# Mamba tower on one Trainium2 core: conv taps in a row behind the scan, and TensorE's projections ahead of its state sums

## Chip, cores and metric

The kernel runs on one core of a Trainium2 chip. The metric is the device time of one execution in microseconds; the time of the kernel before is the median of three runs. Engines are named as in the profile: PE is TensorE, DVE VectorE, ACT ScalarE, POOL GpSimd, SP the engine that issues most DMAs.

## What is computed

The input has 16 sequences of 375 frames with 128 features. A token layer (a window of 5 frames, ReLU, an affine normalisation) makes 371 tokens of width 256. A two-directional Mamba block follows, and then a mixture of 64 experts with 4 chosen for each token. Only the Mamba block concerns the change. For each direction it computes

```python
xz = einsum("bld,ed->ble", rmsnorm(x), inproj); xc, z = split(xz, 2)
xc = silu(causal_conv(xc, convw, convb))           # 4 taps along the tokens
xdbl = einsum("ble,fe->blf", xc, xproj)
dt = softplus(einsum("blr,er->ble", xdbl[..., :R], dtw) + dtb)
h = exp(dt * A) * h + (dt * xc) * B                # per channel e and state n, along the tokens
y = sum_n h * C + xc * Dp
out = einsum("ble,de->bld", y * silu(z), outproj)
```

with E = 512 channels, 16 states and R = 64; both directions' results are normalised and added.

## The kernel before

The program has two halves: `tower` (token layer and Mamba block) and `experts`. The tower works through 32 *units*, one for each sequence and direction; a loop turn (`Fori`) holds two units, called the first and the second unit of a turn, and the program's first and last unit stand outside the loop. A unit has 32 *steps* (SS). A step handles one state n for half of the channels (two blocks of 128, MC = 2): steps 0 to 15 the first half, 16 to 31 the second. While unit u is scanned, the projections, the conv, the softplus and, in every second unit, the tokens of a later unit are prepared beside it. Each engine has a program of its own, written out by step, and engines meet only in semaphores; the order on an engine is the order of the code.

What a step s does for the state:

- ACT, `decay` (L631): two exponentials into PSUM tile da, one of two buffers. It is issued one step ahead and waits for the scan two states before. `copy_b` (L641) copies a row of B for an even state into b_ps.
- DVE, `drive` (L852, even states) or POOL, `drive` (L983, odd states): dbx = dtx * B. DVE issues the drive of state s + 1 in odd step s.
- DVE, `scan` (L869): hs = the recurrence along 742 columns.
- POOL, `weigh` (L993): pr = hs * C, one step later. This is the product meant in the prediction. There are four buffers each of dbx, hs and pr.
- PE, `add_state` (L471): adds pr into y_ps by two matmuls with the identity, two steps later.
- DVE, `gate` (L876): at steps 2 and 18 it multiplies the 16 summed states by silu(z). add_state of the next half waits for it.

What is prepared for the next unit, and at which step:

- PE `inproj` (L442) for x blocks 0 to 3 at steps 0, 2, 4, 6 (table F_X) and z blocks at 24 to 27; `outproj` (L489, L491) of the unit before at 8, 9, 12; `xproj` (L451) at 11; `dtproj` (L460) at 14 to 17; in every second unit `tokens` (L422, L423) at 19, 20, 22 and `tokens_t` (L432) at 28, 29. All write the one PSUM tile `misc`, so each waits (`fill`) until the last content is taken.
- ACT `take_x` (L556) copies an x block from misc to xc with the last tap's weight, at steps 1, 3, 5, 7, behind the decay of that step; `silu` (L572, L575, with table loads) at step 8; softplus at 15 to 23.
- DVE `convolve` (L814) adds the other three taps, at steps 1, 3, 5, 7. Tap 0 waits for take_x (semaphore xa_done), taps 1 and 2 for the tap before (semaphore conv); misc is free for the next projection when all three are done. In unit 0's preparation (`PROLOGUE`), which runs ahead of everything, no scan stands between them.
- DVE `limit` (L819), a clamp of 1484 columns in SBUF, at step 21, behind `take_tokens` (L777) in every second unit.

Before the change DVE's odd step is: tap 0, drive, tap 1, scan, tap 2. PE's step s is: add_state of state s - 2, then outproj, then the projections of `prepare`.

Of the kernel before, what the change touches and what calls it, by code (L numbers as in the profile page):

```python
# [24 lines left out]
EC = E // 128  # L25
NS = 16
R = 64
TAPS = 4
# [18 lines left out]
F_X, F_OUT, F_XP, F_DT = [0, 2, 4, 6], [(8, 9), (12,)], 11, [14, 15, 16, 17]  # L47
# [42 lines left out]
def tower(nc, t, h2_dram, x_dram, rows_dram):  # L90
# [7 lines left out]
    with ctx:  # L98
# [135 lines left out]
        def at(u, s):  # L234

            return (u, s) if 0 <= s < SS else (after(u, s // SS), s % SS)
# [9 lines left out]
        PROLOGUE = (0, -1)  # L246
# [160 lines left out]
        def _(pe):  # L407
# [55 lines left out]
            def add_state(u, s):  # L463
                p, n, d = s // NS, s % NS, u[1] % 2
                if n == 0:

                    if later(due := cnt(u, 2, p)):
                        pe.wait_ge(y2_done, due)
                pe.wait_ge(p_done, cnt(u, SS, s + 1))
                for m in range(MC):  # L470
                    mm = nc.tensor.matmul(y_ps[:, m, 0:L], ident[:, :], pr[s % NP][:, m, 0:L],  # L471
                                          start=(n == 0), stop=(n == NS - 1))
                mm.then_inc(sum_done, 1)
                if n in N_SKIP:
                    m = N_SKIP.index(n)
                    nc.tensor.matmul(y_ps[:, m, 0:L], skip[d][:, MC * p + m, :], xc[d][:, MC * p + m, :], start=False, stop=False)
# [18 lines left out]
            def prepare(u, step):  # L495
                for m in range(EC):
                    if step == F_X[m]:
                        inproj(u, m)
                    if step == F_Z[m]:
                        inproj(u, EC + m)  # L500
                    if step == F_DT[m]:
                        dtproj(u, m)
                if step == F_XP:
                    xproj(u)
                if u[1] % 2 == 0:
                    for j in range(3):
                        if step == F_TOK[j // 2][j % 2]:
                            tokens(u, batch(u, 1, 1), j)
                    for c in range(2):
                        if step == F_TT[c]:  # L510
                            tokens_t(u, batch(u, 1, 1), c)

            def unit(u, before=True, own=True, nxt=True):
                for step in range(SS if own else F_OUT[1][0] + 1):
                    at_u, s = at(u, step - 2)
                    if own if at_u == u else before:
                        add_state(at_u, s)
                    for j in range(3):
                        if before and step == F_OUT[j // 2][j % 2]:
                            outproj(u, j)  # L520
                    if nxt:
                        prepare(u, step)

            pe.wait_ge(setup_done, 1)
            for j in range(3):
# [235 lines left out]
        def _(dve):  # L761
# [114 lines left out]
                nc.vector.tensor_tensor(y2[:, MC * p:MC * p + MC, :], y_ps[:, :, 0:L], sz[d][:, MC * p:MC * p + MC, :], ALU.mult).then_inc(y2_done, 1)  # L876

            def prepare(u, step):
                if u[1] % 2 == 0:
                    q = batch(u, 1, 1)  # L880
                    for j in range(2):
                        if step == T_TAKE[j]:
                            take_tokens(u, q, j)
                        if step == T_SHIFT[j]:
                            shift_tokens(u, q, j)
                    if step == T_TOKV:
                        tokens(u, q)
                if step == T_LIMIT:
                    limit(u)
                if step == T_BIG_V:  # L890
                    log1p_big(u)
                if step == T_SMALL:
                    log1p_small(u)
                if step == T_ADD:
                    add_dt(u)
                if step == T_DTX:
                    form_dtx(u)

            def taps(u, step, k):
                for m in range(EC):  # L900
                    if step == F_X[m] + 1:
                        convolve(u, m, k)

            def unit(u, before=True, own=True, nxt=True):
                for step in range(SS if own else T_GATE + 1):
                    if before and step == T_GATE:
                        gate(after(u, -1), 1)
                    if own and step == T_GATE + NS:
                        gate(u, 0)
                    if nxt:  # L910
                        taps(u, step, 0)
                    at_u, s = at(u, step + 1)
                    if s % 2 == 0 and (own if at_u == u else nxt):
                        drive(at_u, s)
                    if nxt:
                        taps(u, step, 1)
                    if own:
                        scan(u, step)
                    if nxt:
                        taps(u, step, 2)  # L920
                        prepare(u, step)

            for x in da:
# [35 lines left out]
                shift_tokens(PROLOGUE, 0, j)  # L959
            tokens(PROLOGUE, 0)  # L960
            for step in range(SS):
                for k in range(TAPS - 1):
                    taps(PROLOGUE, step, k)
                prepare(PROLOGUE, step)
            drive((0, 0), 0)
            unit((0, 0), before=False)
# [800 lines left out]
```

## Time and profile before

| | |
|---|---|
| median of three runs | 4315.09 us (4314.34 to 4323.29) |
| profiled execution, its own time | 4321.6 us |
| its span | 4319.7 us |
| busy: POOL / DVE / PE / ACT | 3286.2 / 3258.1 / 3103.6 / 2393.8 us |
| share of the span: POOL / DVE / PE / ACT | 76% / 75% / 72% / 55% |
| mean granted clock of PE | 0.87 |

The scan half takes the first 3600 us or so, the expert half the rest. No engine is busy throughout, so the page's groups are read for the idle time that stands ahead of them and for what ended it; the timeline of a unit then shows the order of the waits. In a timeline row the numbers are start, duration, and at the end the idle time of the engine before it with what ended it. Rows of the same kind are merged (x2).

### The profile page before, as it was taken

How to read it: one execution, taken by the hardware profiler on the slowest of the kernel's cores; microseconds unless marked ns; L12 is line 12 of the kernel's file. 1: busy time of each engine (PE TensorE's matmuls, PEld its weight loads, DVE VectorE, ACT ScalarE, POOL GpSimd, SP SyncE). 2: the span in 40 equal slices, each digit the busy share in tenths (PEclk: the TensorE clock that was granted, in tenths of full speed). 3: DMA queues.
4: the chain of work that ended last, by engine and by line, in shares of the span. 5: the costliest groups of instructions: out<-in, count | busy, mean ns of one | idle time of the engine just before them, and what ended most of it. 6: DMA issues, size and time to landing. Idle time of an engine off the chain costs nothing. (4 is left out here: it accounts for less than half of the span.)

```text
span 4319.7 us, 51719 instructions
## 1 busy us (share of the span) xinstructions
PE 3103.6 (72%) x10332; PEld 1841.0 (43%) x10332; DVE 3258.1 (75%) x4225; ACT 2393.8 (55%) x4671; POOL 3286.2 (76%) x2057
## 2 busy tenths in 40 slices
PE   2677777777777777777777777777777774445987
PEld 1344434443444344444444444444444442334775
DVE  1578787878787878787878787878787885886566
ACT  0566565656565656565655655656565662113765
POOL 3488788878887888788878888888888895664376
PEclk8788989889988998899889988998889897556999
DMA  1233334343333343333333433333333333624898
GB/s 55 93 133 116 133 113 140 113 137 115 132 118 135 113 134 119 132 113 133 119 133 113 139 113 132 120 133 113 133 119 133 114 132 113 234 92 141 256 325 292
DMA packets 234154, 591.77 MB, mean 137 GB/s; under 512 B 21569, under 2 KB 147282, under 8 KB 233682
## 3 DMA queue, kind: packets, MB, share of 16 engines
q1 hardware_dynamic: 215890, 540.58, 36.2%
q0 software_dynamic: 18048, 49.31, 3.5%
q14 instruction: 202, 1.65, 0.1%
q8 instruction: 14, 0.23, 0.0%
HBM read 518.45 MB, written 104.77 MB: 144 GB/s over the span
## 5 line engine op out<-in xcount | busy, mean ns | idle before, releaser
L993 POOL TENSOR_TENSOR pr<-hs,grp 128x742 f32<-128x742 f32 x1024 | 1860.1, 1827 | 606.4 <-DVE hs L869 605.1
L471 PE MATMUL y_ps<-pr,ident 128*128 128x371 f32 x4096 | 1657.2, 539 | 478.1 <-POOL pr L993 345.9
L869 DVE TENSOR_TENSOR_SCAN hs<-da,dbx 128x744 f32<-128x744 f32 x1024 | 1715.4, 1693 | 206.2 <-ACT da L631 104.1
L631 ACT ACTIVATE da<-dt,neg_a 128x370 f32<-128x370 f32 x2048 | 1084.2, 562 | 858.6 <-DVE hs L869 849.8
L471 PEld LDWEIGHTS y_ps<-pr,ident 128*128 128x128 f32 x4096 | 825.1, 212 | 1169.5 <-POOL pr L993 592.8
L983 POOL TENSOR_TENSOR dbx<-dtx,grp 128x742 f32<-128x742 f32 x512 | 860.5, 1681 | 54.8 <-DVE dtx L841 54.8
L442 PE MATMUL misc<-u_t,w_in 128*128 128x371 f32 x1024 | 443.8, 562 | 251.8 <-DVE xc L814 150.8
L852 DVE TENSOR_TENSOR dbx<-dtx,b_ps 128x742 f32<-128x742 f32 x512 | 465.7, 910 | 44.3 <-ACT b_ps L641 44.3
L814 DVE SCALAR_TENSOR_TENSOR xc<-misc,vec,xc 128x368 f32<-128x368 f32 (+2 forms) x384 | 227.3, 592 | 334.3 <-ACT xc L556 334.0
L641 ACT ACTIVATE b_ps<-grp 128x371 f32<-128x371 f32 x512 | 243.4, 475 | 333.1 <-DVE dbx L852 294.8
L442 PEld LDWEIGHTS misc<-u_t,w_in 128*128 128x128 f32 x1024 | 213.1, 220 | 468.4 <-DVE xc L814 192.0
L1707 POOL DMA_INDIRECT h_all<-y_dram,taken x188 | 188.2, 1001 | 175.0 <-SPq L1323 105.8
L1695 POOL DMA_INDIRECT x_dram<-hn_all,pos x188 | 184.0, 979 | 83.8 <-issue 56.3
L422 PE MATMUL misc<-tokw,x_t 128*128 128x256 f32 (+1 forms) x510 | 142.7, 435 | 89.1 <-DVEq L956 68.5
L491 PE MATMUL misc<-w_out,y 128*128 128x256 f32 (+1 forms) x768 | 191.2, 394 | 0.0
L1418 PE MATMUL up_ps<-hn_t,h_all 128*128 128x128 f32 x1008 | 165.5, 287 | 34.5 <-ACT h_all L1493 21.5
L422 PEld LDWEIGHTS misc<-tokw,x_t 128*128 128x128 f32 (+1 forms) x510 | 111.1, 221 | 130.3 <-DVEq L956 68.5
L491 PEld LDWEIGHTS misc<-w_out,y 128*128 128x128 f32 (+1 forms) x768 | 151.1, 197 | 26.4
L1418 PEld LDWEIGHTS up_ps<-hn_t,h_all 128*128 128x128 f32 x1008 | 133.2, 192 | 58.0 <-DVE hn_t L1639 38.4
L1426 PE MATMUL dn_ps<-h_all,at 128*128 128x256 f32 x504 | 151.4, 382 | 0.7 <-ACT at L1474 0.5
L556 ACT ACTIVATE xc<-misc,vec 128x371 f32<-128x371 f32 x128 | 83.4, 652 | 111.8 <-PE misc L442 111.2
L460 PE MATMUL misc<-xp,w_r 128*128 128x371 f32 x256 | 111.3, 516 | 39.6 <-ACT spm L595 39.0
(147 smaller groups left out, 3432.7 us busy)
## 6 DMA issues: line engine op xcount, KB each, us to landing
grp<-rows_dram SPq DMA_DIRECT2D x512, 742.0 KB, 4.0
x_dram<-in_zeros SPq DMA_DIRECT2D x15, 2176.0 KB, 11.7
h_all<-x_dram SPq DMA_DIRECT2D x84, 384.0 KB, 5.5
y_dram<-h_all SPq DMA_DIRECT2D x84, 384.0 KB
w_all<-in_experts SPq DMA_DIRECT2D x8, 2048.0 KB, 20.9
h_all<-h_dram SPq DMA_DIRECT2D x46, 128.0 KB
out<-h_all SPq DMA_DIRECT2D x46, 128.0 KB
h_all<-h_dram SPq DMA_DIRECT2D x3, 1536.0 KB, 7.1
```

Source lines behind the costliest of these rows:

```text
L422: nc.tensor.matmul(out, x_t[:, t0 + c:t0 + c + n], tokw[:, c, :], start=(c == 0), stop=False)
L442: mm = nc.tensor.matmul(misc[:, 0:L], w_in[d][:, c, m * 128:(m + 1) * 128], u_t[:, c, :], start=(c == 0), stop=(c == 1))
L471: mm = nc.tensor.matmul(y_ps[:, m, 0:L], ident[:, :], pr[s % NP][:, m, 0:L], start=(n == 0), stop=(n == NS - 1))
L491: mm = nc.tensor.matmul(out, y2[:, m, t0:t0 + n], w_out[d][:, m, :], start=False, stop=(m == EC - 1))
L631: a = nc.scalar.activation(da[s % NA][:, m * LP + 1:m * LP + L], dt_[d][:, MC * p + m, 1 - d:L - d], ACT.Exp, scale=neg_a[d][:, MC * p + m ...
L641: nc.scalar.activation(b_ps[:, 0:L], grp[g % NG][:, 2, :], ACT.Copy).then_inc(b_copied, 1)
L814: nc.vector.scalar_tensor_tensor(x, misc[:, of[0]:of[1]], vec[d][:, m, k:k + 1], x, ALU.mult, ALU.add).then_inc(conv, 1)
L852: nc.vector.tensor_tensor(dbx[s % NX][:, :, d:d + L], dtx[d][:, MC * p:MC * p + MC, :], b_ps[:, None, 0:L].to_broadcast([128, MC, L]), ALU ...
L869: nc.vector.tensor_tensor_scan(o, a, b, 0.0, ALU.mult, ALU.add).then_inc(h_done, 1)
L983: nc.gpsimd.tensor_tensor(dbx[s % NX][:, :, d:d + L], dtx[d][:, MC * p:MC * p + MC, :], grp[g % NG][:, 3, None, :].to_broadcast([128, MC, ...
L993: nc.gpsimd.tensor_tensor(pr[s % NP][:, :, 0:L], hs[s % NH][:, :, d:d + L], grp[g % NG][:, s % 2, None, :].to_broadcast([128, MC, L]), ALU ...
L1418: mm = nc.tensor.matmul(up_ps[p][:, 0:128], wx[k % DEEP][:, c * HX:(c + 1) * HX], xs_t[k % DEEP][:, c, :], start=(c == 0), stop=(c == 1))
```

## The change

On DVE the three taps of an x block no longer stand apart around drive and scan; they come one behind the other at the end of the odd step, in `prepare`. On PE the state sum of a step goes behind that step's out projection and `prepare`. No instruction is added or removed.

```diff
 # PE
             def unit(u, before=True, own=True, nxt=True):
                 for step in range(SS if own else F_OUT[1][0] + 1):
-                    at_u, s = at(u, step - 2)
-                    if own if at_u == u else before:
-                        add_state(at_u, s)
                     for j in range(3):
                         if before and step == F_OUT[j // 2][j % 2]:
                             outproj(u, j)
                     if nxt:
                         prepare(u, step)
+                    at_u, s = at(u, step - 2)
+                    if own if at_u == u else before:
+                        add_state(at_u, s)
 # DVE
             def prepare(u, step):
+                for m in range(EC):
+                    if step == F_X[m] + 1:
+                        for k in range(TAPS - 1):
+                            convolve(u, m, k)
...
-            def taps(u, step, k):
-                for m in range(EC):
-                    if step == F_X[m] + 1:
-                        convolve(u, m, k)
...
-                    if nxt:
-                        taps(u, step, 0)
                     at_u, s = at(u, step + 1)
                     if s % 2 == 0 and (own if at_u == u else nxt):
                         drive(at_u, s)
-                    if nxt:
-                        taps(u, step, 1)
                     if own:
                         scan(u, step)
                     if nxt:
-                        taps(u, step, 2)
                         prepare(u, step)
```

DVE in the loop's first unit, from the scan of step 4 on, before. L814 are the taps, L852 the drive, L869 the scan; register instructions that carry a wait stand as rows of their own.

```order
L869 SCALAR_TENSOR_TENSOR hs<-da,dbx 128x744 [waits p_done,da_done]
L808 REGISTER_ALU
L814 SCALAR_TENSOR_TENSOR xc<-misc,vec,xc 128x368 [waits xa_done]
L848 REGISTER_ALU
L852 TENSOR_TENSOR dbx<-dtx,b_ps 128x2x371 [waits h_done,b_copied]
L810 REGISTER_ALU
L814 SCALAR_TENSOR_TENSOR xc<-misc,vec,xc 128x369 [waits conv]
L861 REGISTER_ALU [waits dbx_p]
L869 SCALAR_TENSOR_TENSOR hs<-da,dbx 128x744 [waits p_done,da_done]
L810 REGISTER_ALU
L814 SCALAR_TENSOR_TENSOR xc<-misc,vec,xc 128x370 [waits conv]
```

The same place in the changed program:

```order
L869 SCALAR_TENSOR_TENSOR hs<-da,dbx 128x744 [waits p_done,da_done]
L848 REGISTER_ALU
L852 TENSOR_TENSOR dbx<-dtx,b_ps 128x2x371 [waits h_done,b_copied]
L861 REGISTER_ALU [waits dbx_p]
L869 SCALAR_TENSOR_TENSOR hs<-da,dbx 128x744 [waits p_done,da_done]
L808 REGISTER_ALU
L814 SCALAR_TENSOR_TENSOR xc<-misc,vec,xc 128x368 [waits xa_done]
L810 REGISTER_ALU
L814 SCALAR_TENSOR_TENSOR xc<-misc,vec,xc 128x369 [waits conv]
L810 REGISTER_ALU
L814 SCALAR_TENSOR_TENSOR xc<-misc,vec,xc 128x370 [waits conv]
```

The wait for xa_done has moved behind the drive and the odd scan, and the two waits for conv now follow each other directly.

PE in the same unit, steps 4 and the start of 5, before. L471 is add_state, L442 the projection.

```order
L469 REGISTER_ALU
L471 MATMUL y_ps<-pr,ident 128x371 [waits p_done]
L471 MATMUL y_ps<-pr,ident 128x371
L411 REGISTER_ALU
L442 MATMUL misc<-u_t,w_in 128x371 [waits conv]
L442 MATMUL misc<-u_t,w_in 128x371
L469 REGISTER_ALU
L471 MATMUL y_ps<-pr,ident 128x371 [waits p_done]
```

The same place in the changed program:

```order
L411 REGISTER_ALU
L442 MATMUL misc<-u_t,w_in 128x371 [waits conv]
L442 MATMUL misc<-u_t,w_in 128x371
L469 REGISTER_ALU
L471 MATMUL y_ps<-pr,ident 128x371 [waits p_done]
L471 MATMUL y_ps<-pr,ident 128x371
L469 REGISTER_ALU
L471 MATMUL y_ps<-pr,ident 128x371 [waits p_done]
```

The projection with its wait for conv stands ahead of the sum of state 2 instead of behind it.

PE in the same unit, steps 16 and 17, before. L460 is dtproj.

```order
L471 MATMUL y_ps<-pr,ident 128x371 [waits p_done]
L471 MATMUL y_ps<-pr,ident 128x371
L411 REGISTER_ALU
L460 MATMUL misc<-xp,w_r 128x371 [waits dt_taken]
L469 REGISTER_ALU
L471 MATMUL y_ps<-pr,ident 128x371 [waits p_done]
L471 MATMUL y_ps<-pr,ident 128x371
L411 REGISTER_ALU
L460 MATMUL misc<-xp,w_r 128x371 [waits dt_taken]
```

The same place in the changed program:

```order
L460 MATMUL misc<-xp,w_r 128x371 [waits dt_taken]
L469 REGISTER_ALU
L471 MATMUL y_ps<-pr,ident 128x371 [waits p_done]
L471 MATMUL y_ps<-pr,ident 128x371
L411 REGISTER_ALU
L460 MATMUL misc<-xp,w_r 128x371 [waits dt_taken]
L469 REGISTER_ALU
L471 MATMUL y_ps<-pr,ident 128x371 [waits p_done]
L471 MATMUL y_ps<-pr,ident 128x371
```

The last sum of the first half (state 15), for which the gate of step 18 waits, now stands behind the fourth dt projection.

## Rows read from the trace of the kernel before

**Rows 1.** The costliest groups of the page (columns: busy, mean of one, idle before).
```profile
L993 POOL TENSOR_TENSOR pr<-hs,grp 128x742 f32<-128x742 f32 x1024 | 1860.1, 1827 | 606.4 <-DVE hs L869 605.1
...
L814 DVE SCALAR_TENSOR_TENSOR xc<-misc,vec,xc 128x368 f32<-128x368 f32 (+2 forms) x384 | 227.3, 592 | 334.3 <-ACT xc L556 334.0
```

**Rows 2.** Windows (length; busy PE, PEld, DVE, ACT, POOL; clock): loop turn, steps 0-7, 11-31.
```profile
2007.69:2226.00 218.31, 165.47 (x472) 92.48 (x471) 174.09 (x147) 131.50 (x243) 179.15 (x105) 0.90 0.36 125
2003.91:2034.52 30.61, 20.84 (x53) 11.06 (x52) 21.41 (x23) 12.16 (x23) 20.50 (x14) 0.89 0.56 194
2047.00:2107.00 60.00, 46.00 (x121) 24.40 (x119) 55.15 (x37) 39.65 (x79) 57.18 (x33) 0.86 0.32 115
```

**Rows 3.** Timeline of DVE, first unit of a turn, steps 0 to 10.
```profile
2003.91 1.71 DVE L869 TENSOR_TENSOR_SCAN hs<-da,dbx 128x744 f32<-128x744 f32 x1 [1.40 <-issue]
...
2032.66 0.60 DVE L814 SCALAR_TENSOR_TENSOR xc<-misc,vec,xc 128x368 f32<-128x368 f32 x1 [1.71 <-ACT xc L556]
2033.18 0.92 DVE L852 TENSOR_TENSOR dbx<-dtx,b_ps 128x742 f32<-128x742 f32 x1
2034.01 0.59 DVE L814 SCALAR_TENSOR_TENSOR xc<-misc,vec,xc 128x369 f32<-128x369 f32 x1
2034.52 1.69 DVE L869 TENSOR_TENSOR_SCAN hs<-da,dbx 128x744 f32<-128x744 f32 x1
2036.14 0.57 DVE L814 SCALAR_TENSOR_TENSOR xc<-misc,vec,xc 128x370 f32<-128x370 f32 x1
...
2043.81 1.71 DVE L869 TENSOR_TENSOR_SCAN hs<-da,dbx 128x744 f32<-128x744 f32 x1 [3.05 <-ACT da L631]
```

**Rows 4.** Timeline of ACT, same unit: two copies, and the decay behind SiLU.
```profile
2017.20 0.66 ACT L556 ACTIVATE xc<-misc,vec 128x371 f32<-128x371 f32 x1 [1.91 <-PE misc L442]
...
2024.60 0.64 ACT L556 ACTIVATE xc<-misc,vec 128x371 f32<-128x371 f32 x1
...
2042.71 1.06 ACT L631 ACTIVATE da<-dt,neg_a 128x370 f32<-128x370 f32 x2
```

**Rows 5.** Timeline of PE, same unit: add_state of state 0, the third projection.
```profile
2012.72 2.12 PE L471 MATMUL y_ps<-pr,ident 128*128 128x371 f32 x4 [4.05 <-DVE y L876]
...
2022.00 1.52 PE L442 MATMUL misc<-u_t,w_in 128*128 128x371 f32 x4 [2.35 <-DVE xc L814]
```

**Rows 6.** Timeline of DVE in the prologue: the second row of taps.
```profile
105.03 1.88 DVE L814 SCALAR_TENSOR_TENSOR xc<-misc,vec,xc 128x368 f32<-128x368 f32 x3 [3.63 <-ACT xc L556]
```

**Rows 7.** Timeline of DVE: scans 0 and 7, the program's first unit and a turn's second.
```profile
151.09 1.71 DVE L869 TENSOR_TENSOR_SCAN hs<-da,dbx 128x744 f32<-128x744 f32 x1
...
179.12 1.69 DVE L869 TENSOR_TENSOR_SCAN hs<-da,dbx 128x744 f32<-128x744 f32 x1
...
2106.21 3.29 DVE L869 TENSOR_TENSOR_SCAN hs<-da,dbx 128x744 f32<-128x744 f32 x2
...
2140.18 1.70 DVE L869 TENSOR_TENSOR_SCAN hs<-da,dbx 128x744 f32<-128x744 f32 x1
```

**Rows 8.** Timeline of PE, first unit: add_state of state 15, the fourth dt projection.
```profile
2061.66 1.41 PE L471 MATMUL y_ps<-pr,ident 128*128 128x371 f32 x4
...
2062.95 0.89 PE L460 MATMUL misc<-xp,w_r 128*128 128x371 f32 x2
```

**Rows 9.** Timeline of DVE: gate, scan 21 and clamp, first unit; tokens, second.
```profile
2063.20 0.93 DVE L876 TENSOR_TENSOR y<-y_ps,sz 128x742 f32<-128x742 f32 x1 [1.52 <-PE y_ps L471]
...
2072.69 1.71 DVE L869 TENSOR_TENSOR_SCAN hs<-da,dbx 128x744 f32<-128x744 f32 x1 [2.10 <-POOL dbx L983]
2074.31 5.32 DVE L819 TENSOR_SCALAR spm<-spm 128x1484 f32<-128x1484 f32 x1
...
2186.79 0.70 DVE L777 SCALAR_TENSOR_TENSOR misc<-misc,tok_rows 128x512 f32<-128x512 f32 x1 [5.69 <-PE misc L423]
```

**Rows 10.** Timeline of POOL: the product behind the clamp, first and second unit.
```profile
2081.33 3.20 POOL L993 TENSOR_TENSOR pr<-hs,grp 128x742 f32<-128x742 f32 x1 [2.48 <-DVE hs L869]
...
2190.01 1.76 POOL L993 TENSOR_TENSOR pr<-hs,grp 128x742 f32<-128x742 f32 x1 [3.96 <-DVE hs L869]
```

More of the change, by code:

```diff
@@ L961, in _ @@
             for step in range(SS):
-                for k in range(TAPS - 1):
-                    taps(PROLOGUE, step, k)
                 prepare(PROLOGUE, step)
```

## The prediction

> **What bounds the kernel now.** I began with the costliest groups. GpSimd's product L993 has the most busy time (1860 us) and sat idle 606 us before it, nearly all for VectorE's scan; VectorE's conv tap L814 is cheap (592 ns) but cost VectorE 334 us of idle time, all for the copy L556 on ScalarE [rows 1]. So GpSimd waits for VectorE, and VectorE waits at the taps. The windows say where. Over one batch element (two units, 218.31 us) GpSimd is busy 179.15 us, VectorE 174.09, TensorE 165.47. In the stretch with the taps (30.61 us) both are busy only some two thirds (21.41 and 20.50), while from step 10 or so GpSimd works 57.18 of 60.00 us [rows 2]. There are two regimes: a late one that GpSimd sets, and an early one, steps 0 to 9, in which nothing is full and a chain of waits sets the pace.
>
> VectorE's timeline shows the chain. Before a first tap VectorE stands idle 1.71 us, counted from the end of the even scan ahead of it [rows 3]. The copy that it waits for comes on ScalarE behind the decay of the state two later, and that decay waits for that same even scan: the copy at 2024.60 itself waits for nothing else [rows 4]. In the second pair it is worse: ScalarE waits 1.91 us for TensorE there [rows 4], since the projection stood behind add_state of state 0, which had to wait 4.05 us for VectorE's gate [rows 5].
>
> **The change, part by part.**
>
> *Taps behind the scan.* At an odd step VectorE now does drive, scan, then three taps. The copy is ready about 1.71 us after the even scan; drive and scan fill 0.83 (2033.18 to 2034.01) and 1.62 us (2034.52 to 2036.14), 2.45 together [rows 3]. The copy is early by 0.74 us and the wait goes. What is late next is VectorE itself. A pair of steps then takes two scans, a drive and a row.
>
> *Three taps in a row* each wait for the one before, which the scan and the drive hid so far. The prologue has such rows: 1.88 us for three [rows 6]. Instructions overlap by 0.07 us (2034.52 + 1.69 against 2036.14), so a row takes 1.81 us of VectorE's time; apart, they took 0.52 (2032.66 to 2033.18), 0.51 and 0.5 [rows 3]. The row thus adds 0.28 us, four times a unit; I take the prologue's price, as it is the same row of instructions, and it is inside the sum below. The Trainium skill (VectorE: DVE Perf Modes, "The DRAIN you can't avoid") measured that a semaphore after each of a row of copies costs nothing extra. Here the trace does not agree (1.88 against 1.5 to 1.6); by the rule 0.28 x 3 x 31, some 26 us, would be gained besides.
>
> *The projection ahead of add_state* takes the gate out of the second pair's chain: the projection waits only for the row of taps before it (2.35 us idle, then 1.52 us of work [rows 5]). add_state s is now behind it, up to a row later, but GpSimd needs that state's buffer back only four states on, over 8 us; I cost this at nothing.
>
> *Sum for a unit.* From scan 0 to scan 7 the new order has seven scans (7 x 1.62 = 11.34), four drives (3.32), one gate (0.83, taken as long as a drive) and three rows (5.43): 20.92 us. Before, it took 2034.52 - 2003.91 = 30.61 us in the first unit of a loop turn [rows 3], and 2140.18 - 2107.82 = 32.36 in the second, where scan 0 is the later of the two scans that begin at 2106.21; in the first unit of the program 179.12 - 151.09 = 28.03, with no gate [rows 7]. Gains: 9.7, 11.4 and 7.9 us. GpSimd has two products and a drive per pair, at most 3 x 1.83 = 5.5 us [rows 1], VectorE now 3.24 + 0.83 + 1.81 = 5.88: VectorE sets the pace, so GpSimd does not swallow the gain. ScalarE carries it over the seam: the decay of state 9 waits only for scan 7, SiLU with its table loads follows, then the decay of state 10 (2042.71), and scan 10 starts right behind (2043.81, after an idle 3.05 us) [rows 3, 4]. So scan 10 moves as far as scan 7, and what lies behind is GpSimd's regime, shifted whole.
>
> *The dt projections* come ahead of add_state too, and this goes against us. The gate of step 18 waits for add_state 15, which started at 2061.66 and now stands behind the fourth dt projection, at 2062.95; that one waits for ScalarE [rows 8]. It can start at 2062.95 + 0.89 less an overlap, 2.0 to 2.2 us later. VectorE waited 1.52 us at this gate and will wait some 3.5. But three scans on it waited 2.10 us for GpSimd's drive [rows 9], and GpSimd itself runs behind there, so the 2.0 just fits: I take nothing, and keep 2.0 for the range.
>
> *The token products* of the second unit move ahead of add_state 17 and 18. VectorE waited 5.69 us for them [rows 9]. That wait should go, but not all of it is a gain. The clamp L819 behind it took 5.32 us in the first unit: it ended at 2079.63, 0.8 us after GpSimd had run dry (2081.33 - 2.48 = 2078.85) [rows 9, 10]. In the second unit GpSimd runs dry at 2190.01 - 3.96 = 2186.05 [rows 10], so the clamp ends near 2186.9 instead of 2188.3: 1.5 us.
>
> *The rest* (out projections, x projection, z, transposes ahead of add_state) leaves GpSimd's buffers some steps of room; nothing. No DMA is moved; the group loads follow GpSimd's products, and a pair of early steps, 5.88 us, stays longer than GpSimd's 5.5 at which they keep up in the late part. The expert half is unchanged.
>
> Sum: 15 x 9.7 + 15 x 11.4 + 7.9 + 15 x 1.5 = 347 us. The profiled execution took 4321.6 us (span 4319.7 and 1.9 around it), 6.5 above the median 4315.1; 4321.6 - 347 = 3974.6, and against the median 4315 - 347 = **3968 us**. About 0.2% is what a measurement of this kernel can tell from no change.
>
> **Rivals.**
>
> 1. *The late gate is paid in full* because GpSimd's lag at step 18 is smaller than before: 2.0 x 31 = 62 us, 4030. For it: the 2.10 us cover is bare. Against: the second unit has more room, and from step 10 on nothing else differs. 0.16.
>
> 2. *The clamp needs no dry GpSimd.* The clamp then waits only for the GpSimd instruction that is running, under 2 us, in both units. GpSimd's idle 2.48 and 3.96 us [rows 10] would go from the second unit at least: 15 x 2.5 = 38 us more, 3930. That is what the Trainium skill would give (SBUF — State Buffer, "SBUF: two separate sides": whichever of the two starts first holds the shared port pair for its whole instruction, and the other blocks). Against: 5.32 us is longer than any single product, so here the trace does not agree. 0.07.
>
> 3. *Row to row becomes a chain*: row, projection, copy, with a decay and an add_state between. The prologue's chain has 5.51 us from row to row (1.88 + 3.63 idle [rows 6]); with 1.06 for a decay [rows 4] and 1.52 for an add_state, as long as a projection [rows 5], 8.1 instead of 5.88, four times a unit: 2.2 x 4 x 31 = 273 us lost again, 4240. Against: decay and add_state have the drive's and the scan's time. 0.08.
>
> 4. *GpSimd is the bound throughout* and swallows it all: 4315. For it: it is the busiest engine, and its work is not touched. The Trainium skill (Perfetto Trace Analysis, "Identifying the Most-Contended Engine") says to optimise the engine of highest occupancy first; by that alone this change brings nothing. Against: 10.1 us idle in 30.61 [rows 2]; the trace agrees only for the late regime. 0.04.
>
> 5. *Slower: TensorE's clock.* Its work is packed differently; if the granted clock falls, TensorE becomes the bound. It is busy 165.47 us per element at 0.90. In 195 us (218.3 - 22.6) it is full at 0.90 x 165.47 / 195 = 0.76; slower than before below 0.90 x 165.47 / 218.3 = 0.68. At 0.65 an element takes 229 us: 15 x 10.8 = 162 us more, 4480. Against: the rows show 0.86 to 0.90 [rows 2], the same work comes denser, and so far the engine has waited up to 4 us at a time. 0.03.
>
> That leaves 0.62 for the forecast, whose own range is 3945 to 4000 (the row's price, 2.0 us at some gates, the clamp). The order of instructions shows that the change does what it says, so that is no case of its own. **Range**: with rivals 1 and 2 and a part-way gain, 3925 to 4070, which leaves out rivals 3 to 5 and some tails, under 2 in 10. Faster: forecast and rivals 1 to 3, 0.93; same: rival 4, 0.04; slower: rival 5, 0.03.
>
> **What would show it.** VectorE's idle before L814 falls from 334 us to under 40; three taps start 0.6 to 0.7 us apart; scan 0 to scan 7 takes 21 us in both units; GpSimd's idle before L993 falls from 606 to some 260 us, and its busy share from 76% to about 83%. The idle before the gate of step 18 rises by some 2 us a unit while idle for GpSimd's drive falls as much; the wait for the token products goes, and the clamp L819 takes about 5 us in both units. It is wrong if L814 still waits, if the L869 scans gain a wait of over 1 us in steps 1 to 9, or if the time lost at the gate shows up in GpSimd's idle time.

## The result and the profile after

| | before | changed |
|---|---|---|
| median | 4315.16 us (4314.34 to 4323.29) | 3983.12 us (3980.39 to 3987.04) |
| ratio | 1 | 0.9227, 95% interval 0.9211 to 0.9243 |
| profiled execution, its own time | 4321.6 us | 3982.04 us |
| its span | 4319.7 us | 3980.2 us |

With one more run of the kernel before, its median is 4315.16 us here. 332 us went by the medians, 339.6 us from profiled execution to profiled execution; the forecast said 347 and 3968 us. In the changed kernel the product stands in L985 (before L993) and GpSimd's drive in L975 (before L983); VectorE's, ScalarE's and TensorE's lines keep their numbers.

The page of the changed kernel, VectorE's busy time and then GpSimd's product:

```profile
PE 2949.4 (74%) x10332; PEld 1800.3 (45%) x10332; DVE 3328.6 (84%) x4225; ACT 2371.8 (60%) x4671; POOL 3281.4 (82%) x2057
...
L985 POOL TENSOR_TENSOR pr<-hs,grp 128x742 f32<-128x742 f32 x1024 | 1859.9, 1826 | 272.3 <-DVE hs L869 268.9
```

VectorE's groups (lines view) in the changed kernel:

```profile
L869 DVE TENSOR_TENSOR_SCAN hs<-da,dbx 128x744 f32<-128x744 f32 x1024 | 1715.8, 1693 | 105.7 <-ACT da L631 56.1 <-POOL dbx L975 21.4 <-issue 11.4
L814 DVE SCALAR_TENSOR_TENSOR xc<-misc,vec,xc 128x368 f32<-128x368 f32 (+2 forms) x384 | 228.5, 595 | 37.8 <-ACT xc L556 28.8
L819 DVE TENSOR_SCALAR spm<-spm 128x1484 f32<-128x1484 f32 x32 | 157.4, 4917 | 19.9 <-ACT dtx L609 19.9
L876 DVE TENSOR_TENSOR y<-y_ps,sz 128x742 f32<-128x742 f32 x64 | 59.2, 926 | 119.7 <-PE y_ps L471 119.7
L777 DVE SCALAR_TENSOR_TENSOR misc<-misc,tok_rows 128x512 f32<-128x512 f32 (+1 forms) x34 | 18.6, 546 | 14.1 <-PE misc L423 14.0
```

The product costs what it cost, but GpSimd's idle time ahead of it fell from 606 to 272 us, and the taps' from 334 to 38 [rows 1]. Four of these groups in the kernel before:

```profile
L869 DVE TENSOR_TENSOR_SCAN hs<-da,dbx 128x744 f32<-128x744 f32 x1024 | 1715.4, 1693 | 206.2 <-ACT da L631 104.1 <-POOL dbx L983 73.7 <-POOL pr L993 20.1
...
L819 DVE TENSOR_SCALAR spm<-spm 128x1484 f32<-128x1484 f32 x32 | 96.6, 3017 | 18.2 <-ACT dtx L609 18.2
...
L876 DVE TENSOR_TENSOR y<-y_ps,sz 128x742 f32<-128x742 f32 x64 | 59.2, 926 | 53.4 <-PE y_ps L471 53.4
...
L777 DVE SCALAR_TENSOR_TENSOR misc<-misc,tok_rows 128x512 f32<-128x512 f32 (+1 forms) x34 | 18.7, 551 | 103.0 <-PE misc L423 103.0
```

So the gate waits longer than before, the scans wait less for GpSimd's drive, the tokens (L777) hardly wait any more, and the clamp (L819) takes longer on the mean.

Windows of the changed kernel: a loop turn, the first unit's scan 0 to scan 7, and sixty microseconds of the late part (columns as in [rows 2]):

```profile
2015.34:2211.55 196.21, 152.73 (x471) 88.23 (x470) 178.72 (x147) 129.70 (x243) 178.90 (x105) 0.96 0.40 139
2015.34:2036.14 20.80, 16.61 (x46) 8.96 (x45) 20.59 (x21) 9.82 (x20) 17.94 (x13) 0.92 0.78 257
2048.00:2108.00 60.00, 44.68 (x129) 23.58 (x127) 54.71 (x38) 39.49 (x79) 57.18 (x33) 0.94 0.34 122
```

A turn takes 196.21 us in place of 218.31. In the early stretch VectorE is now busy 20.59 of 20.80 us (before 21.41 of 30.61); in the late one GpSimd is busy 57.18 of 60, to the digit as before [rows 2].

VectorE's timeline: the program's first unit (scans 0 and 7), a turn's first unit (steps 0 to 10), and its second:

```profile
149.15 1.71 DVE L869 TENSOR_TENSOR_SCAN hs<-da,dbx 128x744 f32<-128x744 f32 x1
...
169.04 1.70 DVE L869 TENSOR_TENSOR_SCAN hs<-da,dbx 128x744 f32<-128x744 f32 x1
...
2015.34 1.71 DVE L869 TENSOR_TENSOR_SCAN hs<-da,dbx 128x744 f32<-128x744 f32 x1 [1.36 <-issue]
2016.96 0.90 DVE L852 TENSOR_TENSOR dbx<-dtx,b_ps 128x742 f32<-128x742 f32 x1
2017.78 1.70 DVE L869 TENSOR_TENSOR_SCAN hs<-da,dbx 128x744 f32<-128x744 f32 x1
2019.39 1.85 DVE L814 SCALAR_TENSOR_TENSOR xc<-misc,vec,xc 128x368 f32<-128x368 f32 x3
...
2036.14 1.71 DVE L869 TENSOR_TENSOR_SCAN hs<-da,dbx 128x744 f32<-128x744 f32 x1
...
2067.45 0.93 DVE L876 TENSOR_TENSOR y<-y_ps,sz 128x742 f32<-128x742 f32 x1 [3.73 <-PE y_ps L471]
...
2074.77 1.70 DVE L869 TENSOR_TENSOR_SCAN hs<-da,dbx 128x744 f32<-128x744 f32 x1
2076.39 5.00 DVE L819 TENSOR_SCALAR spm<-spm 128x1484 f32<-128x1484 f32 x1
...
2107.95 3.29 DVE L869 TENSOR_TENSOR_SCAN hs<-da,dbx 128x744 f32<-128x744 f32 x2
...
2114.31 1.88 DVE L814 SCALAR_TENSOR_TENSOR xc<-misc,vec,xc 128x368 f32<-128x368 f32 x3 [0.41 <-ACT xc L556]
...
2131.01 1.70 DVE L869 TENSOR_TENSOR_SCAN hs<-da,dbx 128x744 f32<-128x744 f32 x1
...
2171.86 0.67 DVE L777 SCALAR_TENSOR_TENSOR misc<-misc,tok_rows 128x512 f32<-128x512 f32 x1
2172.44 5.25 DVE L819 TENSOR_SCALAR spm<-spm 128x1484 f32<-128x1484 f32 x1
```

In the first unit the row of taps follows the odd scan without a wait; the second unit's first row waits 0.41 us. From scan 0 (in the second unit the later of the two at 2107.95, so 2109.56) to scan 7 it takes 19.89, 20.80 and 21.45 us. In the first unit the gate waits 3.73 us (1.52 before) and the scan ahead of the clamp no longer waits for GpSimd's drive; in the second the tokens no longer wait [rows 9].

GpSimd's timeline: the last product before it runs dry and the one behind the clamp, first unit and second:

```profile
2079.07 1.52 POOL L985 TENSOR_TENSOR pr<-hs,grp 128x742 f32<-128x742 f32 x1
2083.07 3.20 POOL L985 TENSOR_TENSOR pr<-hs,grp 128x742 f32<-128x742 f32 x1 [2.48 <-DVE hs L869]
...
2175.16 1.74 POOL L985 TENSOR_TENSOR pr<-hs,grp 128x742 f32<-128x742 f32 x1
2179.39 1.75 POOL L985 TENSOR_TENSOR pr<-hs,grp 128x742 f32<-128x742 f32 x1 [2.49 <-DVE hs L869]
```

In both units GpSimd has nothing more from 2080.59 and 2176.90 on, and the clamp ends 0.8 us later (2081.39, 2177.69). GpSimd's wait behind it is 2.5 us in the second unit too, where it was 3.96 [rows 10].

### The profile page after: what moved, and what is told of

Its sections match the earlier page's. It is cut to its first block and busy times, and to the rows that moved or that the text cites. A ratio compares the mean times of both kernels' runs of the same rounds, so it can differ in the third digit from the quotient of the medians.

```text
span 3980.2 us, 51719 instructions
## 1 busy us (share of the span) xinstructions
PE 2949.4 (74%) x10332; PEld 1800.3 (45%) x10332; DVE 3328.6 (84%) x4225; ACT 2371.8 (60%) x4671; POOL 3281.4 (82%) x2057
## 5 line engine op out<-in xcount | busy, mean ns | idle before, releaser
L985 POOL TENSOR_TENSOR pr<-hs,grp 128x742 f32<-128x742 f32 x1024 | 1859.9, 1826 | 272.3 <-DVE hs L869 268.9
L869 DVE TENSOR_TENSOR_SCAN hs<-da,dbx 128x744 f32<-128x744 f32 x1024 | 1715.8, 1693 | 105.7 <-ACT da L631 56.1
L471 PE MATMUL y_ps<-pr,ident 128*128 128x371 f32 x4096 | 1517.5, 503 | 208.1 <-POOL pr L985 171.6
L471 PEld LDWEIGHTS y_ps<-pr,ident 128*128 128x128 f32 x4096 | 794.0, 200 | 809.5 <-POOL pr L985 289.1
L975 POOL TENSOR_TENSOR dbx<-dtx,grp 128x742 f32<-128x742 f32 x512 | 858.9, 1678 | 56.5 <-DVE dtx L841 56.5
L442 PE MATMUL misc<-u_t,w_in 128*128 128x371 f32 x1024 | 446.5, 565 | 267.7 <-DVE xc L814 150.2
L852 DVE TENSOR_TENSOR dbx<-dtx,b_ps 128x742 f32<-128x742 f32 x512 | 463.5, 905 | 52.1 <-ACT b_ps L641 52.0
L442 PEld LDWEIGHTS misc<-u_t,w_in 128*128 128x128 f32 x1024 | 205.8, 216 | 485.3 <-DVE xc L814 210.9
L422 PE MATMUL misc<-tokw,x_t 128*128 128x256 f32 (+1 forms) x510 | 151.6, 455 | 158.8 <-DVE hr_new L787 89.9
L814 DVE SCALAR_TENSOR_TENSOR xc<-misc,vec,xc 128x368 f32<-128x368 f32 (+2 forms) x384 | 228.5, 595 | 37.8 <-ACT xc L556 28.8
L491 PE MATMUL misc<-w_out,y 128*128 128x256 f32 (+1 forms) x768 | 183.1, 381 | 0.0
L819 DVE TENSOR_SCALAR spm<-spm 128x1484 f32<-128x1484 f32 x32 | 157.4, 4917 | 19.9 <-ACT dtx L609 19.9
L876 DVE TENSOR_TENSOR y<-y_ps,sz 128x742 f32<-128x742 f32 x64 | 59.2, 926 | 119.7 <-PE y_ps L471 119.7
```

The lines of the kernel that those rows point to most:

```text
L422: nc.tensor.matmul(out, x_t[:, t0 + c:t0 + c + n], tokw[:, c, :], start=(c == 0), stop=False)
L442: mm = nc.tensor.matmul(misc[:, 0:L], w_in[d][:, c, m * 128:(m + 1) * 128], u_t[:, c, :], start=(c == 0), stop=(c == 1))
L491: mm = nc.tensor.matmul(out, y2[:, m, t0:t0 + n], w_out[d][:, m, :], start=False, stop=(m == EC - 1))
L814: nc.vector.scalar_tensor_tensor(x, misc[:, of[0]:of[1]], vec[d][:, m, k:k + 1], x, ALU.mult, ALU.add).then_inc(conv, 1)
L852: nc.vector.tensor_tensor(dbx[s % NX][:, :, d:d + L], dtx[d][:, MC * p:MC * p + MC, :], b_ps[:, None, 0:L].to_broadcast([128, MC, L]), ALU ...
L869: nc.vector.tensor_tensor_scan(o, a, b, 0.0, ALU.mult, ALU.add).then_inc(h_done, 1)
```

## The experiments

The theory was the prediction's own: the taps' half brings most of it, the late gate is covered, the tokens bring some 20 us. Each edit is made in the changed kernel. That kernel itself, run again later, took 3977.91 us instead of 3983.12, so a difference of some 5 us between runs taken apart says nothing. Of the code, only the lines that matter are shown.

**The taps' half alone** (TensorE in the order of before):

```diff
+                    add_state(at_u, s)      # ahead of outproj and prepare, as before
...
-                    add_state(at_u, s)
```

> Only VectorE's half of the change (taps in a row behind the scan); TensorE keeps add_state ahead of its projections. Theory (most of the gain comes from the taps; the projection order is worth the second pair's wait and the tokens): the row of the second pair waits 1 to 2 us for its copy, L814's idle is 50 us more than in the changed kernel (38), and the wait for the token products L777 is back near 100 us, worth 22; about 4055 us. Rival (the projection order is needed for all four rows): L814 idle over 200 us, about 4200 or more. Rival (the projection order is worth nothing): 3983.

4000.26 us, ratio 0.9267 [0.9252, 0.9283]: 315 us of the 332 gained, so the expected time was 55 us too high. VectorE's groups:

```profile
L814 DVE SCALAR_TENSOR_TENSOR xc<-misc,vec,xc 128x368 f32<-128x368 f32 (+2 forms) x384 | 228.8, 596 | 51.3 <-ACT xc L556 42.2
L777 DVE SCALAR_TENSOR_TENSOR misc<-misc,tok_rows 128x512 f32<-128x512 f32 (+1 forms) x34 | 18.7, 551 | 91.0 <-PE misc L423 91.0
```

The taps' wait is nearly gone without TensorE's half: in most units the drive and the scan cover the longer chain over the gate as well. Only in 12 of the second units does the second row still wait, 1.1 to 1.3 us. The token wait stays.

**TensorE's half alone** (taps around drive and scan, as before):

```diff
-                        for k in range(TAPS - 1):
-                            convolve(u, m, k)
...
+                        taps(u, step, 0)    # then drive, tap 1, scan, tap 2
```

> Only TensorE's half of the change (projections ahead of add_state); VectorE's taps stay apart around drive and scan. Theory: each first tap still waits about 1.7 us for decay and copy, four times a unit; what goes is the rest of the first and second pair's wait, 2.3 us in the first unit of a turn and 4.1 in the second, and 1.5 at the tokens: 15 x 7.9 = 118 us, about 4197. Rival (the copy was late because of TensorE, not because of the decay): L814's idle goes nearly whole and the time is near 3983.

4233.81 us, ratio 0.9811 [0.9795, 0.9828]: 82 us gained, 37 fewer than expected. The taps:

```profile
L814 DVE SCALAR_TENSOR_TENSOR xc<-misc,vec,xc 128x368 f32<-128x368 f32 (+2 forms) x384 | 227.4, 592 | 265.6 <-ACT xc L556 265.3
```

69 of the taps' 334 us of idle time go, by the shorter chain. With the taps behind the scan there were only 51 left to take, of which TensorE's half takes 13. So the halves do not add up (315 and 82 us against 332): in part they remove the same wait.

**The dt projections behind the sums again:**

```diff
+                    late = step in F_DT
-                    if nxt:
+                    if nxt and not late:
                         prepare(u, step)
...
+                    if nxt and late:        # behind add_state
+                        prepare(u, step)
```

> The changed kernel, with the dt projections of steps 14 to 17 put back behind add_state, so that the gate of step 18 no longer waits for the fourth of them. Theory (the late gate is covered by GpSimd's lag): idle before the gate L876 falls from 120 to about 55 us, idle before the scan for GpSimd's drive rises by as much, time 3983 within 0.2%. Rival (the late gate is paid in full): 62 us faster, 3921.

3981.35 us, ratio 0.9223 [0.9207, 0.9238]: no difference. The groups of scan and gate (the lines stand three lower here):

```profile
L872 DVE TENSOR_TENSOR_SCAN hs<-da,dbx 128x744 f32<-128x744 f32 x1024 | 1716.3, 1694 | 161.7 <-POOL dbx L978 77.6 <-ACT da L634 55.4 <-issue 11.4
L879 DVE TENSOR_TENSOR y<-y_ps,sz 128x742 f32<-128x742 f32 x64 | 59.3, 926 | 53.4 <-PE y_ps L471 53.4
```

The gate waits 66 us less and the scans wait 56 us more for GpSimd's drive: the late gate costs nothing, and rival 1 falls. The granted clock over the program is 0.890 here against 0.899 in the changed kernel, at the same time, so the gain does not hang on the clock either.

**The token products behind the sums again:** the edit above with `late = step in (19, 20, 22)`.

> The changed kernel, with the token products of steps 19, 20 and 22 put back behind add_state. Theory (the clamp waits until GpSimd has run dry, so the products' early arrival is worth only what GpSimd idles less): VectorE waits again 5 to 6 us for them in every second unit, the clamp L819 falls to about 1 us there, GpSimd idles 3.9 instead of 2.5 us: 15 x 1.5 = 22 us slower, 4005. Rival (the wait of 5.69 us was worth its full length): 85 us slower, 4068. Rival (worth nothing): 3983.

3995.58 us, ratio 0.9261 [0.9246, 0.9276]: 12 us slower than the changed kernel by the medians. The clamp and the tokens:

```profile
L822 DVE TENSOR_SCALAR spm<-spm 128x1484 f32<-128x1484 f32 x32 | 87.9, 2747 | 19.9 <-ACT dtx L612 19.9
L780 DVE SCALAR_TENSOR_TENSOR misc<-misc,tok_rows 128x512 f32<-128x512 f32 (+1 forms) x34 | 18.7, 551 | 100.6 <-PE misc L423 100.6
```

87 us of token wait come back, but 70 us leave the clamp, as GpSimd has run dry by the time it starts.

**Only the tokens ahead**, with the taps' half (out, x, z and dt projections behind the sums), beside the changed kernel run again:

```diff
+                    first = step in (19, 20, 22)
+                    if nxt and first:
+                        prepare(u, step)
                     add_state(at_u, s)
...
+                    if nxt and not first:
                         prepare(u, step)
```

> VectorE's half of the change, and of TensorE's half only the token products of steps 19, 20 and 22 ahead of add_state; x, z, dt and out projections stand behind it as before the change. Theory (behind the taps' row the projection order matters only at the tokens): within 5 us of the changed kernel, about 3985, with the gate's idle back near 53 us. Rival (the other projections' order is worth the rest of the difference between the taps alone and the whole change): near 4000.

> The changed kernel as it is, beside the two above, to compare them on one chip: 3983.

3997.76 us, ratio 0.9261 [0.9248, 0.9273], against 3977.91, 0.9212 [0.9199, 0.9224], for the changed kernel: 20 us, so the tokens alone are not what TensorE's half is worth. The taps' group and a second row of a unit:

```profile
L817 DVE SCALAR_TENSOR_TENSOR xc<-misc,vec,xc 128x368 f32<-128x368 f32 (+2 forms) x384 | 229.0, 596 | 62.1 <-ACT xc L559 53.0
...
2133.10 1.88 DVE L817 SCALAR_TENSOR_TENSOR xc<-misc,vec,xc 128x368 f32<-128x368 f32 x3 [1.15 <-ACT xc L559]
```

With the sums ahead again, the second row of a unit waits behind the gate in 21 of the 31 units, mostly 1.0 to 1.3 us; the taps' idle time is 24 us more over the program (62.1 against 37.9 in the rerun). So the x projections bring their part as well. Undoing the tokens costs 12 us, undoing the rest 20, and undoing both (the first experiment) 17, not the sum. The groups show where the tokens' gain is lost: against the taps' half alone, tokens and clamp together take 9.4 us less of VectorE's time here (idle and busy, 178.1 against 187.5), but the taps wait 10.8 us more (62.1 against 51.3). Why the second row then waits in more units is left open.

**Tap 0 between drive and odd scan:**

```diff
-                        for k in range(TAPS - 1):
+                        for k in range(1 if u[1] != -1 else 0, TAPS - 1):   # the row, without tap 0
...
+                            convolve(u, m, 0)       # behind drive, ahead of the odd scan
...
                         scan(u, step)
```

> The changed kernel, with the first tap of a block moved ahead of the odd scan, behind the drive; taps two and three stay behind the scan. Theory (the copy is ready 1.71 us after the even scan, because decay and copy follow it on ScalarE): the drive hides 0.83 of it, so each first tap waits 0.9 us again, four times in 31 units, 109 us, less some 15 for one dependent wait fewer in a row: L814's idle near 140 us, time near 4075. Rival (with TensorE's new order the copy is early in any case): 3983 or a little less.

4119.34 us, ratio 0.9537 [0.9521, 0.9554], 136 us slower than the changed kernel; 92 were expected.

```profile
L814 DVE SCALAR_TENSOR_TENSOR xc<-misc,vec,xc 128x368 f32<-128x368 f32 (+2 forms) x384 | 228.0, 594 | 166.6 <-ACT xc L556 161.9
L988 POOL TENSOR_TENSOR pr<-hs,grp 128x742 f32<-128x742 f32 x1024 | 1860.2, 1827 | 403.2 <-DVE hs L869 400.0 <-PE y_ps L471 1.9
```

The taps wait 129 us more, and about as much arrives as GpSimd's idle time (131 us more). Most rows wait 0.90 us, as expected: the drive's 0.83 us cover less than half of a wait of 1.71; it is the scan that covers the rest. The first row of a unit waits more, some 1.2 us in a turn's first unit and 2.2 in its second, which is some 28 of the 44 us that the expectation missed. By an estimate, 16 more come from scan 7, which itself stands a tap later (0.52 x 31).

**The third tap behind the next even scan**, to break the row:

```diff
-                        for k in range(TAPS - 1):
+                        for k in range(TAPS - 2):
                             convolve(u, m, k)
+                    if step == F_X[m] + 2:
+                        convolve(u, m, TAPS - 2)
```

> The changed kernel, with the third tap of a block put behind the next even scan, so that a row has two taps. Theory: one dependent wait fewer a row is worth 0.13 us, 16 us in all, but the tile misc is free one scan later: third tap, projection and copy then take 0.5 + 0.15 + 1.5 + 0.8 = 2.95 us from the end of the even scan, and the row of the next block comes after 2.45, so three rows a unit wait 0.5 us, 46 us: about 4013. If TensorE is at its lower clock in this stretch, 1.3 us more a row, 4130. Rival (the row's dependent waits are what costs): 3967.

4035.22 us, ratio 0.9344 [0.9327, 0.936], 52 us slower where 30 were expected. The scans of VectorE and the copies of ScalarE:

```profile
L869 DVE TENSOR_TENSOR_SCAN hs<-da,dbx 128x744 f32<-128x744 f32 x1024 | 1716.1, 1693 | 128.7 <-ACT da L631 87.6 <-issue 13.8 <-POOL dbx L977 12.6
```

```profile
L556 ACT ACTIVATE xc<-misc,vec 128x371 f32<-128x371 f32 x128 | 84.4, 660 | 155.1 <-PE misc L442 131.4 <-PE y_ps L471 23.5
```

The copies now wait 131 us for the projection (19.3 in the changed kernel), the taps 20 us more (57.6) and the scans 32 us more for the decay, together the 52 us. So rival 3's chain from row to row is near: when misc comes free one scan later, it begins to show.

**Two forms of the clamp.** One has two inputs in SBUF; the other also writes out a sum (indices left out):

```diff
-  nc.vector.tensor_scalar(spm, spm, LOG_T, None, ALU.min)
+  nc.vector.scalar_tensor_tensor(spm, spm, LOG_T, spm, ALU.min, ALU.min)        # e5
+  nc.vector.tensor_scalar(spm, spm, LOG_T, 0.0, ALU.min, ALU.add, accum_out=clamp_sum)  # e6
```

> The changed kernel, with the clamp L819 written as an instruction with two inputs in SBUF (the same tile twice), as its neighbours L824 and L829 are. Theory (only the one-input form of the clamp waits until GpSimd has run dry; a form with two inputs waits at most for the product that is running, as L824 shows with at most 2.4 us): the clamp falls from 4.9 to 2 to 3.4 us, GpSimd no longer idles 2.5 us there but is held up to 1.7 us by it: 25 us faster, 3958. Rival (every instruction that contends with GpSimd waits until it is dry): 5.7 us, 3983 or some 15 us more.

> The changed kernel, with the clamp L819 also writing a sum of its output to a column that nobody reads (the form with a sum, which by the Trainium skill, SBUF — State Buffer, Who interferes with whom, does not use the shared ports). Theory: the clamp then takes about 1.7 us whatever GpSimd does, plus a short read of the sum; GpSimd's idle 2.5 us behind it goes in all 31 units: 77 us faster, 3906. Rival (the clamp's 5 us are not a wait for GpSimd): still 5 us, 3983.

Two inputs: 4003.5 us, ratio 0.9268 [0.9253, 0.9284], 20 us slower than the changed kernel by the medians, near what the rival gave and not faster as the theory had it. With a sum: 3973.24, ratio 0.9199 [0.9184, 0.9215], where 3906 was expected; the interval overlaps the changed kernel's, so a gain is not shown. The clamp with two inputs:

```profile
L819 DVE SCALAR_TENSOR_TENSOR spm<-spm 128x1484 f32<-128x1484 f32 x32 | 179.1, 5596 | 19.9 <-ACT dtx L609 19.9
```

VectorE around the clamp with a sum (the lines stand one lower; L830 is the next step of the softplus), and GpSimd beside it:

```profile
2069.75 1.67 DVE L820 TENSOR_SCALAR_CACHE_REDUCE spm<-spm 128x1484 f32<-128x1484 f32 x1
...
2072.97 5.92 DVE L830 SCALAR_TENSOR_TENSOR dt<-dtx,log_t,dt 128x1484 f32<-128x1484 f32 x1
```

```profile
2072.36 3.25 POOL L986 TENSOR_TENSOR pr<-hs,grp 128x742 f32<-128x742 f32 x2
2075.54 1.78 POOL L976 TENSOR_TENSOR dbx<-dtx,grp 128x742 f32<-128x742 f32 x1
2081.42 4.73 POOL L986 TENSOR_TENSOR pr<-hs,grp 128x742 f32<-128x742 f32 x2 [4.09 <-DVE hs L870]
```

The clamp now takes 1.67 us in the middle of GpSimd's work. The wait has moved to the next instruction with two inputs in SBUF: it takes 5.92 us (mean 5528 ns over the program, 2313 in the changed kernel) and ends 1.6 us after GpSimd's last instruction at 2077.32. So it is no matter of the clamp: in 30 of the 31 units, whichever contending instruction comes first in this stretch waits until GpSimd is dry.

**The clamp with a sum on top of only the tokens:**

> The same with the clamp in its form with a sum. Theory (the wait for a dry GpSimd is only handed on to the next instruction with two inputs): about 10 us under the kernel without it, 3975, and L829 takes 5 to 6 us. Rival (the two add up with more room at the gate): below 3950.

3991.05 us, ratio 0.9239 [0.9227, 0.9252]: 7 us under the same kernel with the plain clamp, where the theory had about 10; the intervals overlap, so even that is not clear of noise. The 3975 written down was too low because it built on 3985 for the kernel with only the tokens ahead, which took 3997.76. The wait was handed on here too: the softplus step behind the clamp takes a mean of 5755 ns. No version clearly beats the changed kernel.

## Why the prediction came out as it did

*Taps behind the scan.* Borne out by its own sign: idle before L814 fell to 37.8 us ("under 40"), of which some 22 are the four rows of the prologue, and moving one tap ahead of the scan brings some 0.90 us a row back, more at the first rows. This half alone is worth 315 us.

*Three taps in a row.* The rows take 1.85 us against the 1.88 taken; with 0.6 us for the last tap, the starts are (1.85 - 0.6) / 2 = 0.62 us apart. Three taps with other work between took 1.5 to 1.6 us [rows 3], so the price of a row stood rightly in the sum; the row of two bears it out, at 1.13 us for two taps (2055.82 to 2056.95 there) and 0.49 for the third by itself. The Trainium skill (VectorE: DVE Perf Modes, "The DRAIN you can't avoid") measured, for copies, that a semaphore after each costs nothing extra. The 26 us that the prediction worked out from that were not gained, but that does not test the rule: no run here has the same row without its semaphores.

*The sum for a unit.* Here a term was mis-sized. The forecast was 20.92 us from scan 0 to scan 7 in every unit of a turn, and it came to 20.80 in the first (gain 9.8 against 9.7) and 21.45 in the second (10.9 against 11.4); the program's first unit gained 28.03 - 19.89 = 8.1 against 7.9. The step that failed is "the copy is early by 0.74 us and the wait goes", for the second unit's first row, which waits 0.41 us. ScalarE's copy and TensorE ahead of it in the changed kernel:

```profile
2113.62 0.66 ACT L556 ACTIVATE xc<-misc,vec 128x371 f32<-128x371 f32 x1 [1.28 <-PE y_ps L471]
```

```profile
2108.89 1.51 PE L471 MATMUL y_ps<-pr,ident 128*128 128x371 f32 x4 [1.52 <-POOL pr L985]
...
2110.86 1.41 PE L442 MATMUL misc<-u_t,w_in 128*128 128x371 f32 x4
2112.11 2.93 PE L471 MATMUL y_ps<-pr,ident 128*128 128x371 f32 x8
```

The first copy of a unit waits for more than the decay: for the projection, and, as it overwrites xc, for the sums of the unit before up to state 30 (`take_x`, `sum_done`). In the second unit TensorE comes late to both, out of GpSimd's late stretch (1.52 us idle for its product). The new order of the two is not the reason: with the sums ahead again, in the run of the taps' half alone and in that of only the tokens, the same row waits 0.34 to 0.36 us in the second units (0.41 here), there for the projection. The rest of the second unit's half microsecond is scan 1, which begins 0.21 us behind VectorE's drive (2112.19) as GpSimd's drive ends only at 2112.00. The prediction had looked at the second pair's copy and at the third's, not at the first, and had taken GpSimd to be no bound in this stretch.

*The sum as a whole.* A turn gained 22.10 us against 22.6: 9.81 + 10.91 at the taps and 1.38 in the rest, where 1.5 stood for the tokens. 15 x 22.10 + 8.1 = 339.6 us is the whole difference of the profiled executions. That it fits to the tenth is luck, as one turn stands for fifteen: counted from scan 0 to scan 0 (2003.91 to 2222.31), a turn before took 218.40 us, which would make it 22.19. The error of 7.4 us is in the main 15 times the half microsecond of the second unit. The medians differ by 7.6 us less, mostly because the profiled execution of before lay 6.5 us above its median.

*The projection ahead of add_state* cost nothing that the runs show, but the prediction saw it as a part of the taps' gain. The taps' half alone removes nearly all of that wait; TensorE's half then adds 17 us, through the second rows and the tokens.

*The rest.* That the group loads keep up held only just: ScalarE's idle time for them rose from 14.3 to 49.1 us, up to 3.4 us at a time. Little of that reached VectorE: its idle time before the drives that need the loaded row (L852) went from 44.3 to 52.1 us.

*The dt projections.* Right, with their cover: the gate waits 2.2 us longer in both units, and of the waits for GpSimd's drive the 2.10 us of the first are gone and the 2.80 of the second fell to 0.76. Undone, the time stays as it is.

*The tokens and the clamp.* The wait goes and the clamp gets longer, as forecast; undone, 12 us are lost by the medians where 22 (15 x 1.5) had been put down. Rival 2 falls: the clamp still ends only after GpSimd has run dry.

*The other rivals.* Rival 3 did not occur, but the row of two shows it a short way off. Rival 4 falls by 332 us: the busiest engine of before was not the bound of the early stretch. The rule of the Trainium skill (Perfetto Trace Analysis, "Identifying the Most-Contended Engine") names GpSimd as the engine to optimise first, and the trace does not speak against that: GpSimd's idle time before its product fell by 334 us, as much as the gain. What falls is the rival's reading, that a change which leaves GpSimd's own work alone brings nothing. Rival 5 went the other way: the granted clock over a turn is 0.96, from 0.90 [rows 2].

## What to carry to other kernels

A dependent instruction that stands right behind the work that its producer also waits for pays the producer's whole latency; put behind independent work of that length, on the same engine, it costs only its own time, and both can be read off a timeline before the change. Where two edits shorten the two sides of one wait, they are not worth the sum of what each is worth alone. A wait for a shared resource that is taken off one instruction can fall to the next one that needs it, as it did at the clamp; so what it is worth is counted only up to the point where the waiting engine, here GpSimd, is fed again.

## What was not expected of the hardware

At the clamp's place a VectorE instruction that contends with GpSimd did not get its turn when GpSimd's current instruction ended, but only when GpSimd had nothing left: the plain clamp took 5.00 and 5.25 us, the form with two inputs 5.60 on the mean, the softplus step in its place 5.92, each across several GpSimd instructions of 1.5 to 1.8 us. Only the form with a sum did not wait (1.67 us). The end is fixed: in all 31 units of the changed kernel the clamp ended 0.78 to 0.80 us after GpSimd ran dry. The form with two inputs ended 1.55 to 1.57 us after it in 30 units, and so did the softplus step; in the two exceptions, 2.29 us (at 1301.11) and 2.90 (at 211.03), VectorE had its turn when the running GpSimd instruction ended. In the prologue, with GpSimd idle, clamp and two-input form take 0.93 and 1.70 us. So each of them looks like a wait followed by nearly the whole instruction, not like an instruction that runs slowly beside GpSimd. It is not so everywhere. A later step of the softplus in the changed kernel, VectorE first and then GpSimd beside it:

```profile
2093.39 2.52 DVE L836 TENSOR_TENSOR dt<-dt,spq 128x1484 f32<-128x1484 f32 x1
```

```profile
2092.60 1.75 POOL L975 TENSOR_TENSOR dbx<-dtx,grp 128x742 f32<-128x742 f32 x1
2094.32 2.96 POOL L985 TENSOR_TENSOR pr<-hs,grp 128x742 f32<-128x742 f32 x1
```

Here VectorE had its turn at the first boundary: L836 takes 1.67 us where nothing is beside it (2194.80 in the same timeline), so it waited some 0.85 us, until the drive ended at 2094.35, and GpSimd's product then took 2.96 us. What decides between the two is left open. Which forms contend is as the Trainium skill has it (SBUF — State Buffer, "Who interferes with whom": `tensor_scalar` can, but not the form that also writes out its accumulator, and an instruction with two inputs in SBUF does with a GpSimd instruction that reads SBUF), and the trace agrees (5.00 against 1.67 us, and 5.60). The same section gives the shared ports to whichever side issues first, for its whole instruction. At L836 the trace agrees with that; at the clamp it does not, if it is read as a wait for one instruction.
